# Splitting the latents one chunk ahead of the second attention and seven inside its first units

**Profile.** How to read it: one execution, slowest core, us unless ns; L and a number is a source line. 1 busy time by engine, 2 the same in 40 slices (tenths; PEclk the granted TensorE clock), 3 DMA queues, 4 the chain that set the end, 5 groups by cost and what they waited for, 6 DMA issues and landing times.

```text
span 1299.4 us, 36455 instructions
## 1 busy us (share of the span) xinstructions
PE 1039.3 (80%) x13489; PEld 821.8 (63%) x13489; DVE 889.0 (68%) x2508; ACT 877.5 (68%) x1832; POOL 868.5 (67%) x983
## 2 busy tenths in 40 slices
PE   0569899994987379999999999999999982478760
PEld 0445677772544258888887878778787862356640
DVE  5689788885787767677676667667776763455545
ACT  0559899992665468888887878778888871355540
POOL 1170699993666747778678788788888886255561
PEclk9959655555999589999999999999999995698985
DMA  9995000000122001112212222121222211222216
GB/s 220 258 284 125 7 16 16 16 16 6 34 43 52 5 2 34 35 27 31 47 35 51 39 39 56 29 61 34 49 42 39 52 35 57 74 71 69 70 38 194
DMA packets 181539, 78.15 MB, mean 60 GB/s; under 512 B 116137, under 2 KB 177620, under 8 KB 181371
## 3 DMA queue, kind: packets, MB, share of 16 engines
q1 hardware_dynamic: 161563, 61.71, 21.9%
q0 software_dynamic: 4544, 8.67, 2.2%
q10 hardware_dynamic: 15264, 5.51, 1.7%
HBM read 19.54 MB, written 30.47 MB: 38 GB/s over the span
## 4 chain that ended last, share of the span: by engine, by line
PE 45%; POOL 5%; DVE 4%; issue 4%; another core or an unknown queue 3%; ACT 2%; DMA 1%; SPq 0%; POOLq 0%; ACTq 0%; DVEq 0%
PE bank L1428 12%; PE bank L1476 6%; PE bank L1462 4%; PE bank L1458 4%; PE bank L1459 4%; PE bank L1460 4%; PE bank L1502 3%; PE bank L2083 3%; PE bank L1447 3%; PE bank L2096 2%; POOL tokens L1321 1%; DVE X L2180 1%; POOL attention_pl_l L1221 1%; POOL attention_pl_c L1221 1%
## 5 line engine op out<-in xcount | busy, mean ns | idle before, releaser
L1748 DVE TENSOR_REDUCE attention_negmax<-bank 128x2 f16<-128x410 f32 x256 | 137.6, 579 | 141.6 <-PE bank L1447 141.6
L1221 POOL TENSOR_TENSOR attention_pl_l<-attention_probs_l,attention_ph_l 128x512 f16<-128x512 f32 x128 | 148.4, 1159 | 90.6 <-ACT attention_ph_l L1605 88.4
L637 POOL TENSOR_TENSOR attention_probs_l<-attention_probs,attention_probs_h 77x512 f16<-77x512 f32 x128 | 145.3, 1152 | 53.0 <-ACT attention_probs_h L719 48.8
L1221 POOL TENSOR_TENSOR attention_pl_c<-attention_probs_c,attention_ph_c 77x512 f16<-77x512 f32 x128 | 147.8, 1155 | 0.0
L2202 POOL DMA_INDIRECT outputs<-layer_kv x78 | 82.4, 1056 | 76.4 <-ACT layer_kv L2138 56.5
L1462 PEld LDWEIGHTS bank<-identh,attention_negmax 128*128 128x128 f16 (+1 forms) x1024 | 84.0, 108 | 56.6 <-issue 1.6
L1428 PE MATMUL bank<-layer_kv,ah 128*128 128x128 f16 x1024 | 108.2, 220 | 4.4 <-PEq L2315 4.2
L1476 PE MATMUL bank<-attention_vh_l,attention_ph_l 128*128 128x65 f16 x512 | 95.8, 195 | 18.0 <-POOL attention_pl_c L1221 18.0
L1428 PE MATMUL bank<-v1h,layer_kv 128*128 128x256 f16 (+1 forms) x512 | 106.3, 275 | 1.8 <-DVE attention_vl_c L1755 1.8
L1742 DVE SCALAR_TENSOR_TENSOR attention_tl<-bank,attention_th 128x512 f16<-128x512 f32 x128 | 87.7, 685 | 22.1 <-ACT attention_th L1596 21.9
L1605 ACT ACTIVATE attention_probs_l<-bank 128x512 f32<-128x512 f32 x128 | 76.2, 596 | 37.9 <-PE bank L1462 37.1
(11 more groups left out here) (378 smaller groups left out, 4132.6 us busy)
## 6 DMA issues: line engine op xcount, KB each, us to landing
tokens<-blank SPq DMA_DIRECT2D x1, 18360.0 KB, 70.9
layer_kv<-tokens SPq DMA_DIRECT2D x39, 136.0 KB
ctx<-outputs SPq DMA_DIRECT2D x8, 512.0 KB, 5.5
X<-in_x SPq DMA_DIRECT2D x4, 512.0 KB, 9.3
attention_pay<-attention_pay SPq DMA_DIRECT2D x8, 256.0 KB
out<-X ACTq DMA_DIRECT2D x8, 256.0 KB, 4.8
attention_turned_h<-attention_heads_h SPq DMA_TRANSPOSE x96, 2.2
attention_turned_l<-attention_heads_l SPq DMA_TRANSPOSE x96, 2.4
```

The source lines that it names most:

```text
L637: pool.tensor_tensor(probs_l[:, n % SLOTS], probs[:, n % 2], probs_h[:, n % SLOTS], ALU.subtract).then_inc(p_split, 1)
L1221: last = pool.tensor_tensor(low[:, g % 2], whole[:, g % 2], high[:, g % 2], ALU.subtract)
L1748: last = dve.tensor_reduce(negmax[:, g, 2 * i:2 * i + 2], score[i], AX.X, ALU.max, negate=True)
```

**Old kernel.**

| what | us |
|---|---|
| median of 3 runs | 1304.35 (1301.79 to 1304.62) |
| the profiled execution | 1301.08 |
| its span | 1299.4 |
| GpSimd's first work in the stage, and the end of its last | 425.45, 461.97 |
| end of VectorE's chain for the latents' inverse deviations | 438.52 |
| VectorE, 32 scalings of latents, together | 13.58 |
| TensorE's first product of the attention | 463.16 |
| 480 to 536 of the attention: TensorE, ScalarE, GpSimd, VectorE busy | 56.0, 46.7, 39.5, 37.9 |
| granted clock of TensorE over the run, in 480 to 536 | 0.851, 1.00 |
| four float32 transposes of 128x128 at the full clock (feed-forward) | 0.61 |
| four such transposes in the stage | 1.11 |

**Task.**

```python
xn = layer_norm(x, g_x, b_x)            # x: the context here
ln = layer_norm(latents, g_l, b_l)      # latents: _layernorm(x)
q = jnp.einsum('bnd,de->bne', ln, Wq)
kv_in = jnp.concatenate([xn, ln], axis=1)
kv = jnp.einsum('bnd,de->bne', kv_in, Wkv)
k, v = jnp.split(kv, 2, axis=-1)
...
q = q * scale
sim = jnp.einsum('bhid,bhjd->bhij', q, k)
...
attn = jax.nn.softmax(sim, axis=-1)
out = jnp.einsum('bhij,bhjd->bhid', attn, v)
```

**Patch.** The stage keeps the eight chunks of context and one of the latents. The context's rows are normalised two of four by GpSimd and two by ScalarE, in four buffers (PSUM banks 0, 1, 6, 7). The other seven chunks of the latents are split in bodies 1 to 7 of the attention: VectorE normalises chunk n + 1 in body n, TensorE transposes chunk n at the end of body n into bank 7, ScalarE copies it twice behind the values of body n, and GpSimd subtracts chunk n - 1 in body n behind its two subtractions. The float32 copy has one buffer in the attention. The masked keys of a batch are made one sequence later.

The diff without its context lines; the numbers are those of the first line replaced or before the insertion:

```diff
@@ L402
-    def __init__(self, name, rows, src, hi, lo, by=None, mean=None, rstd=None, shift=None, gain=None, bias=None, depth=2):
+    def __init__(self, name, rows, src, hi, lo, by=None, mean=None, rstd=None, shift=None, gain=None, bias=None, depth=2, count=NCH):
@@ L405
-        self.depth = depth
+        self.depth, self.count = depth, count
@@ L415
+            if job.by == "both":
+                job.other = m.sem(f"other_{n}")
@@ L417
-            job.banks = [bank[2 * at + u][:, 0:CH * rows].rearrange("p (c r) -> p c r", r=rows) for u in range(job.depth)]
+            of = [0, 1, 6, 7] if job.by == "both" else [2 * at + u for u in range(job.depth)]
+            job.banks = [bank[i][:, 0:CH * rows].rearrange("p (c r) -> p c r", r=rows) for i in of]
@@ L430
-                for k in range(NCH):
+                for k in range(job.count):
@@ L437
-                if job.by == "gpsimd":
-                    how = (job.rstd[:, one], job.shift[:, one], ALU.mult, ALU.add)
-                else:
-                    how = (job.mean[:, one, 0:1], job.rstd[:, one], ALU.subtract, ALU.mult)
-                last = eng.tensor_scalar(job.normed[:, u, c:c + 1], job.src[:, one, :], *how)
+                last = eng.tensor_scalar(job.normed[:, u, c:c + 1], job.src[:, one, :], job.mean[:, one, 0:1], job.rstd[:, one],
+                                         ALU.subtract, ALU.mult)
@@ L456
+                pe.sem_inc(job.turned, job.depth)
+            for job in jobs:
@@ L458
-                    if job.by:
+                    if job.by == "both":
+                        pe.wait_ge(job.ready, k + 1)
+                        pe.wait_ge(job.other, k + 1)
+                    elif job.by:
@@ L466
-                pe.sem_inc(job.turned, job.depth)
@@ L470
+            def second_half(job, k):
+                u = k % job.depth
+                act.wait_ge(job.turned, k + 1)
+                for c in range(CH // 2, CH):
+                    one = slice(k * CH + c, k * CH + c + 1)
+                    last = act.activation(job.normed[:, u, c], job.src[:, k * CH + c], ACT.Identity, bias=job.shift[:, one],
+                                          scale=job.rstd[:, one])
+                last.then_inc(job.other, 1)
+
@@ L473
+                    if job.by == "both" and k + 2 < NCH:
+                        second_half(job, k + 2)
@@ L483
+                if job.by == "both":
+                    second_half(job, 0)
+                    second_half(job, 1)
@@ L487
+            def first_half(job, k):
+                u = k % job.depth
+                pool.wait_ge(job.turned, k + 1)
+                for c in range(CH // 2):
+                    one = slice(k * CH + c, k * CH + c + 1)
+                    last = pool.tensor_scalar(job.normed[:, u, c:c + 1], job.src[:, one, :], job.rstd[:, one], job.shift[:, one],
+                                              ALU.mult, ALU.add)
+                last.then_inc(job.ready, 1)
+
@@ L490
+                    if job.by == "both" and k + 3 < NCH:
+                        first_half(job, k + 3)
@@ L493
-                    if job.by == "gpsimd" and k + 2 < NCH:
-                        normalise(pool, job, k + 2, u)
@@ L497
-                if job.by == "gpsimd":
-                    normalise(pool, job, 0, 0)
-                    normalise(pool, job, 1, 1)
+                if job.by == "both":
+                    for k in range(3):
+                        first_half(job, k)
@@ L1170
-    masked = m.sem("masked")
+    masked, lat_normed, lat_turned, lat_high, lat_low = (
+        m.sem(n) for n in ("masked", "lat_normed", "lat_turned", "lat_high", "lat_low"))
+    lat_rows, lat_whole = zn, normed_x.rearrange("p c d -> p (c d)").rearrange("p (c s) -> p c s", s=S)
+    lat_bank = bank[7][:, :].rearrange("p (c s) -> p c s", s=S)
@@ L1223
+        def latents_low(k):
+            pool.wait_ge(lat_high, k)
+            pool.tensor_tensor(kv[:, batch(k), LO, LAT], lat_whole, kv[:, batch(k), HI, LAT], ALU.subtract).then_inc(lat_low, 1)
+
@@ L1225
+            if k:
+                pool.wait_ge(lat_normed, k)
@@ L1327
+                if 2 <= b * G + g <= BATCHES:
+                    latents_low(b * G + g - 1)
@@ L1434
+            if g == 0 and b % BATCH == 0 and b:
+                pe.wait_ge(lat_low, b // BATCH)
@@ L1487
+        def turn_latents(k):
+            pe.wait_ge(lat_normed, k)
+            if k >= 2:
+                pe.wait_ge(lat_high, k - 1)
+            for c in range(BATCH):
+                last = pe.transpose(lat_bank[:, c], lat_rows[:, c], w.ident[:])
+            last.then_inc(lat_turned, 1)
+
@@ L1488
+            if t == 0:
+                pe.wait_ge(lat_high, BATCHES - 1)
@@ L1559
+                if 1 <= n < BATCHES:
+                    turn_latents(n)
@@ L1646
+        def latents(k):
+            act.wait_ge(lat_turned, k)
+            if k >= 2:
+                act.wait_ge(lat_low, k - 1)
+            for dst in (lat_whole, kv[:, batch(k), HI, LAT]):
+                last = act.activation(dst, lat_bank, ACT.Identity, bias=w.gb[:, 1:2], scale=w.gb[:, 0:1])
+            last.then_inc(lat_high, 1)
+
@@ L1648
+            if k == 0:
+                act.wait_ge(lat_low, BATCHES - 1)
@@ L1695
+                if 1 <= n < BATCHES:
+                    latents(n)
@@ L1879
+        def normalise_latents(k):
+            if k >= 2:
+                dve.wait_ge(lat_turned, k - 1)
+            for c in range(BATCH):
+                t = BATCH * k + c
+                last = dve.tensor_scalar(lat_rows[:, c:c + 1], w.X[:, t:t + 1, :], w.mv[:, t:t + 1, 0:1], w.rstd[:, t:t + 1],
+                                         ALU.subtract, ALU.mult)
+            last.then_inc(lat_normed, 1)
+
@@ L1883
+                dve.wait_ge(lat_high, k)
@@ L1915
-                if k < BATCHES and b % BATCH < 2 and g in (0, 2):
-                    mask(k, 2 * (b % BATCH) + g // 2)
+                if k < BATCHES and 1 <= b % BATCH < 3 and g in (0, 2):
+                    mask(k, 2 * (b % BATCH - 1) + g // 2)
+                if n < BATCHES - 1:
+                    normalise_latents(n + 1)
@@ L2310
-                              "gpsimd", rstd=w.rstd_c, shift=w.shift_c, gain=gain_x, bias=bias_x),
+                              "both", rstd=w.rstd_c, shift=w.shift_c, gain=gain_x, bias=bias_x, depth=4),
@@ L2312
-                              "vector", w.mv, w.rstd, gain=gain_l, bias=bias_l, depth=4)]
+                              "vector", w.mv, w.rstd, gain=gain_l, bias=bias_l, depth=1, count=1)]
```

**Effect.** About level: a run takes 0.49% less time than it did.

The changed kernel took 1295.96 us (median of 11 runs, 1292.3 to 1299.37), the kernel before, in the same comparison, 1302.13 us (11 runs, 1298.3 to 1304.62). The ratio is 0.9951, 95% interval 0.9935 to 0.9966: faster, by 6.2 us; the interval allows 4.4 to 8.5. The profiled execution took 1297.47 us with a span of 1295.7.

The account below looks back on a forecast made before the run. GpSimd then VectorE were taken to pace the stage, TensorE the attention, whose first units a single-buffer chain would lengthen: 1304.35 - 16.6 + 12.0 = 1299.8 us, likeliest 1300.2 with small waits, range 1295.0 to 1306.5.

Parts of the forecast that it names:

- faster the likeliest: Whole kernel: chance 0.64 of coming out faster, against 0.21 for within 0.2% and 0.15 for slower.
- the forecast's own sum: Whole kernel: 1304.35 less 16.6 in the stage plus 12.0 in the attention, 1299.8 us; likeliest 1300.2 with small waits.
- The stage in front: Stage before the second attention: context chunks at about 1.6 us instead of 2.45, attention starting near 446.5, 16.6 us saved.
- the chain through the single float32 buffer: Attention's first units: copies of chunk k wait for GpSimd's subtraction of chunk k-1, about 6.1 us a unit against 4.17.
- The attention's cost: Attention's first units: six longer intervals plus the first transposes and last copies, less slack, lengthen it by about 12 us.
- Its six intervals: Attention's first units: six chain intervals of about 6.1 us, together 11.6 us above 4.17 each.
- Its ends: Attention's first units: last copies, first transposes and about 0.9 us of slack before the next keys' product bring 11.6 to about 12.
- The lower clock: Attention's first units: TensorE, with 1.5 us gaps, gets the lower clock; 4.7 us of work exceeds 6.1; about 1308.
- TensorE's own sum: Attention units with a chunk: 4.17 us of TensorE work plus some 0.5 for four float32 transposes, 4.7 us.

**Why the prediction was right, and where it was off.**

Forecast was 1300.2 us (1295.0 to 1306.5) with faster the likeliest; measured 1295.96, 6.2 us under the kernel before where the forecast's own sum had 4.2 to 4.6. About 2 us of the distance between 1300.2 and 1295.96 are not the change's: the kernel before itself was at 1302.13 in that comparison and 1304.35 in the earlier runs from which the sum started.

**The main cause of the outcome.** The stage ahead of the attention became 17.1 us shorter, and the attention's first ten units gave back 10.7 of them. A unit is four heads of one sequence, and its start is read at ScalarE's first exponential. Both parts had been forecast, and so had the reason for the second, a chain of waits through a single buffer.

**The stage in front: 16.6 us forecast, 17.1 measured.** The forecast was that sharing the context's scalings between two engines and keeping one chunk of latents of eight would bring the attention's first product to 446.5. It came at 446.2. From VectorE's first row statistic to that product it took 37.92 us before and 20.79 after. Context chunks came at 1.75 us, not 1.6 (ScalarE's two scalings and two copies set it). With the context left to GpSimd alone and the seven chunks of latents still moved, it took 26.12; with only the context shared and no chunk moved, 32.05: the parts save 11.8 and 5.9 us, close to the whole.

**What the units cost, the chain through the single float32 buffer: forecast 6.1 us a unit, measured 6.01, against 4.17 before.** In the changed kernel's chain of waits ScalarE's copies of a chunk, the next unit's exponentials, GpSimd's two subtractions and then the chunk's subtraction follow one another in six units; ScalarE waited six times, 6.8 us in all, for GpSimd's subtraction of the chunk. With a second buffer and nothing else changed, the first three of these units fell to 4.61, 4.94 and 4.66 us and the kernel to 1289.78 against 1299.97 for the kernel before; with one buffer and GpSimd subtracting the chunk ahead of the two others, the first two fell to 4.61 and 4.94. So it was the wait, not the added work, that made 6.01.

**The attention's cost: 12.0 us forecast, 10.7 measured between units 0 and 10.** This is the term that was mis-sized. Its six intervals were put at 11.6 above 4.17 each and took 11.0. Its ends, the first transposes and the last copies less about 0.9 us of slack behind them, were put at 0.4 more and came to 0.3 less: the unit with the first transposes took 5.16 us for 4.16, and the units 8 to 9 and 9 to 10 took 3.09 and 5.25 us where they took 4.16 and 5.51 before, so 1.3 came back. In the profiled execution another 0.5 us went ahead of unit 0. It was not in the forecast, and it isn't the change's: with a second buffer, or with an accumulating form of the scalings beside it, the same stage of 20.79 us was followed by the same 8.75 us from first product to first exponential as before.

**The lower clock, named as the way to a slower end, did not come in these units.** The changed kernel's stretches, columns: window, width, busy us and instructions of TensorE, its weight loads, VectorE, ScalarE, GpSimd, granted clock, DMA share, GB/s.

```profile
445.00:465.00 20.00, 16.65 (x162) 12.91 (x163) 12.08 (x34) 11.17 (x25) 6.42 (x8) 0.83 0.01 2
465.00:475.00 10.00, 9.47 (x134) 7.93 (x131) 6.38 (x18) 8.27 (x17) 6.30 (x6) 1.00 0.03 6
475.00:485.00 10.00, 8.19 (x114) 6.40 (x111) 9.30 (x21) 8.08 (x16) 7.05 (x7) 1.00 0.12 24
485.00:495.00 10.00, 9.45 (x124) 7.29 (x124) 7.64 (x22) 7.67 (x17) 6.87 (x7) 1.00 0.14 28
495.00:505.00 10.00, 8.10 (x90) 5.70 (x91) 5.58 (x15) 9.10 (x20) 7.39 (x7) 1.00 0.13 26
```

TensorE was busy 81 to 95% in these units and kept 1.00, the 2.4 GHz level.

**What stayed outside the sum, and where luck comes in.** At unit 10 the changed kernel is 5.7 us ahead (17.1 less 10.7, less the 0.5 ahead of unit 0 and 0.2 by which its stage began later), and the medians say 6.2, with an interval of 4.4 to 8.5. That the two lie so close is in part luck. The profiled executions are only 3.7 us apart (spans of 1299.4 and 1295.7): the changed kernel gained 1.8 us from unit 12 to unit 127 (538.7 to 536.9) and lost 3.8 after it (237.5 to 241.3). Part of that last stretch ran at a lower granted clock, as 90 us of it show, the kernel before and then the changed one, columns as above:

```profile
1151.93:1241.93 90.00, 69.12 (x682) 54.40 (x681) 48.68 (x74) 46.92 (x98) 51.60 (x49) 0.91 0.24 69
1144.43:1234.43 90.00, 71.28 (x662) 56.68 (x659) 47.29 (x71) 45.99 (x95) 51.58 (x48) 0.85 0.23 69
```

The six other profiled executions, of the kernels with parts or variants of the change, took 235.5 to 236.2 us for it. Whether the change has a part in the 241.3 is not shown, with one execution of it. Two executions of one kernel, the one with the context's part alone, had units 12 to 127 at 534.1 and 538.0, so a few microseconds come and go there without any change.

**Which part of the change paid.** The context's part alone was faster than the kernel before by ratios of 0.9895 and 0.9942 in two comparisons; the latents' part alone gave 0.9991 (0.9977 to 1.0005), nothing that can be told from none. The whole change had 0.9951. The seven chunks cost in the units what they save in front. A second buffer alone would not have mended it in full: it brought back 3.1 of the 10.7 us, since VectorE's scalings then fell into GpSimd's work; with an accumulating form of them that did not wait there (a probe, no replacement, as its rows have other values) units 0 to 10 took 47.39 us, against 50.63 with two buffers, 53.68 in the changed kernel and 42.99 before.

**What to carry to other kernels.**

Work that is moved into a pipelined loop costs what its longest new chain costs, not what its instructions cost: follow the new buffer from its writer to its last reader and back to the writer, in each engine's program order, and count what stands between; here that gave 6.1 us a unit, with 6.01 measured, where TensorE's own sum gave 4.7. A wait that is off TensorE's path becomes the path once a single buffer ties two engines' orders together. Removing one such limit shows the next: before adding a buffer, look at which engines will then work at the same time and whether they slow each other. And when parts of a change are measured in several comparisons, look at the kernel before in each: here its median moved by up to 6 us, as much as the gain.

**What the runs showed of the hardware.**

VectorE's scaling of a 128x128 float32 tile from and to SBUF took 0.33 us alone and up to 2.41 beside GpSimd's subtractions (the largest in the kernel with one buffer where GpSimd subtracts the chunk ahead of the two others); four of them filled 4.85 us beside four GpSimd instructions in a row and 1.10 where GpSimd stood still. The same scaling with an accumulated value never took more than 0.40. The Trainium skill, page "SBUF — State Buffer", section "Who interferes with whom", says that VectorE and GpSimd share a pair of ports which an instruction holds whole, that `tensor_scalar` can enter a mode that takes it, and the form with an accumulator can't: the traces agree, with these numbers. In the changed kernel a subtraction of two SBUF tensors on VectorE was also slower beside GpSimd. It took 2.15 us across two of GpSimd's instructions (480.28 to 481.40 and 481.37 to 482.65), and 0.98 in the kernel with two buffers. In the one with GpSimd's order changed it took 0.46: there it began at 481.36, 0.02 ahead of GpSimd's subtraction of the chunk, which then took 1.43 us, where the changed kernel has 1.12. The slow one of the changed kernel:

```profile
480.83 2.15 DVE L1962 TENSOR_TENSOR attention_apart<-layer_kv 128x308 f16<-128x308 f16 x1
```

TensorE began the attention at the lower of its two clock levels (0.50, 1.2 GHz) in every kernel, and how long it stayed there was not the same. The first 4 us from the first product of the kernel before, the changed kernel, the one with two buffers and the one with GpSimd's order changed, columns as in the stretches above:

```profile
463.16:467.16 4.00, 3.56 (x30) 2.76 (x30) 1.59 (x7) 1.51 (x4) 0.53 (x3) 0.66 0.01 2
446.22:450.22 4.00, 3.87 (x30) 3.24 (x30) 1.60 (x7) 1.25 (x3) 0.53 (x3) 0.50 0.02 4
445.00:449.00 4.00, 3.57 (x30) 2.78 (x30) 1.59 (x7) 1.51 (x4) 0.54 (x3) 0.64 0.01 4
445.43:449.43 4.00, 3.87 (x30) 3.26 (x30) 1.59 (x7) 1.25 (x3) 0.53 (x3) 0.50 0.01 4
```

From the first product to the first exponential these took 8.75, 9.29, 8.75 and 9.38 us. The last three have the same stage of 20.79 us in front, so the stage's length does not decide it. Neither does the kernel: two executions of the one with the context's part alone had 0.50 and 0.63 in these 4 us, and took 9.06 and 8.75. What decides it these runs do not show; it is worth up to 0.6 us here.
